# A recommendation tower on one core: steps of 256 samples, and ten tables' halves held in SBUF

## The diff under test

A step is now 256 samples, two tiles and one unit, so there are eight steps. All ten tables' halves have a place in SBUF, and the stores and loads of `saved` are gone. A table lies as 125 partitions of 8 rows each instead of 8 chunks of 128 rows, and the one-hots are 125 x 256 in a ring of ten. The pairs of a tile are read back by 6 DMAs instead of 15. The last tile's scratch traffic is shared between the queues of SyncE, ScalarE and GpSimd. The rows of the gathers have 8 slots instead of 10, and the order of a step is rewritten.

```diff
-STEP = 512
+STEP = 256
-RESIDENT = [2, 5, 8]
-STREAMED = [n for n in range(NP) if n not in RESIDENT]
-RING = 2
+ONEHOT_RING = 10
-PAIR_READS = [[(r * LIST, LISTS_PER_CHUNK * c + r + 1, LIST) for r in range(LISTS_PER_CHUNK)]
-              + [(LISTS_PER_CHUNK * LIST, (13, 13 + CUT * (FEATURES + 1), 14)[c], CUT)] for c in range(CHUNKS)]
+PAIR_READS = [[(0, c + 1, LONG, LONG_STRIDE),
+               (LONG, (7, 7 + CUT * CUT_STRIDE, 14)[c], CUT, CUT_STRIDE)] for c in range(CHUNKS)]
-ROW_SLOTS = 10
+ROW_SLOTS = 8
...
+    if s == 0:
+        return picks[:2] + woven(picks[2:], turns(t) + turns(t + 1)[:1], 1) + prods_of(t) + turns(t + 1)[1:]
+    out = prods_of(t - 1) + woven(picks[:5], turns(t)[:3], 2)
+    out += woven(layers(s - 1), turns(t)[3:], 3) + picks[5:7] + [("y", s - 1, 0)] + woven(picks[7:], turns(t + 1)[:2], 1)
+    out += woven(prods_of(t), turns(t + 1)[2:], 2)
...
-        onehot = sb("onehot", [128, PICK_CHUNKS, STEP], f32r)
-        halves = sb("halves", [128, len(RESIDENT) + RING, PICK_CHUNKS, HALVES, DIM], f32r)
+        onehot = sb("onehot", [128, ONEHOT_RING, STEP], f32r)
+        halves = sb("halves", [128, NP, PICK_CHUNKS, HALVES, DIM], f32r)
...
-                if n in STREAMED:
-                    z = passing(0, n)
-                    sp.dma_start(saved[z, :, :, :, :], halves[:, slot_of(0, n), :, :, :].bitcast(fp32)
-                                 ).then_inc(halves_saved[z % RING], 16)
...
-                    if n in STREAMED and len(STREAMED) <= passing(s, n) + RING < STEPS * len(STREAMED):
-                        load_halves(passing(s, n) + RING)
...
-                split_unit(2 * s - 2)
-                make_onehots(s, 0)
-                weigh(2 * s - 2)
-                for n in range(1, 5):
+                for n in range(5):
                     make_onehots(s, n)
-                split_unit(2 * s - 1)
-                for n in range(5, NP):
+                split_unit(s - 1)
+                make_onehots(s, 5)
+                make_onehots(s, 6)
+                weigh(s - 1)
+                for n in range(7, NP):
                     make_onehots(s, n)
...
-                        last = nc.tensor.matmul(dst, halves[:, slot_of(s, n), c, half, :], onehot[:, c, :],
+                        last = nc.tensor.matmul(dst, halves[0:PICK_PART, n, c, half, :],
+                                                onehot[0:PICK_PART, (g * PICK_CHUNKS + c) % ONEHOT_RING, :],
```

More of the change, by code:

```diff
@@ L36 @@
 NP = 10
-PICK_ROWS = 1000
-PICK_CHUNKS = -(-PICK_ROWS // 128)
-LAST_ROWS = PICK_ROWS - (PICK_CHUNKS - 1) * 128
+PICK_ROWS, PICK_PART = 1000, 125
+PICK_CHUNKS = PICK_ROWS // PICK_PART
+PARTS = [(0, 112), (112, PICK_PART)]
 PICKED = [f for f in range(FEATURES) if ROWS[f] == PICK_ROWS][:NP]
@@ L62 @@
 CHUNKS = 3
[L63 to L66, removed]
-PAIR_READS = [[(r * LIST, LISTS_PER_CHUNK * c + r + 1, LIST) for r in range(LISTS_PER_CHUNK)]
-              + [(LISTS_PER_CHUNK * LIST, (13, 13 + CUT * (FEATURES + 1), 14)[c], CUT)] for c in range(CHUNKS)]
+LONG, LONG_STRIDE = 104, 7
+CUT, CUT_STRIDE = 13, 28
+PAIRS_PER_CHUNK = LONG + CUT
+PAIR_READS = [[(0, c + 1, LONG, LONG_STRIDE),
+               (LONG, (7, 7 + CUT * CUT_STRIDE, 14)[c], CUT, CUT_STRIDE)] for c in range(CHUNKS)]
 READS_PER_CHUNK = len(PAIR_READS[0])
-FLAT = 744
+FLAT = 768
 KC1 = 1 + CHUNKS
 NC1, NC2 = HIDDEN1 // 128, HIDDEN2 // 128
-UNIT_TILES = 2
+UNIT_TILES = TILES
 UNIT = UNIT_TILES * 128
@@ L111, in step_order @@
     picks = [("pick", s, n) for n in range(NP)]
[L112 to L128, removed]
-    if s == STEPS - 1:
[L130 to L134, removed]
+    if s == 0:
[3 more added lines that the diff above has]
+    out += woven(prods_of(t), turns(t + 1)[2:], 2)
+    if s == STEPS - 1:
+        out += prods_of(t + 1) + [("last", c, 0) for c in range(KC1)] + layers(s)[NC1:] + [("y", s, 0)]
     return out
@@ L149, in row @@
         return DIM + hi * (hi - 1) // 2 + lo
-    return [row(start + (FEATURES + 1) * i) for reads in PAIR_READS for _, start, n in reads for i in range(n)]
+    return [row(start + stride * i) for reads in PAIR_READS for _, start, n, stride in reads for i in range(n)]
 def build(nc, gather_ids, pick_ids, bottom_t, tables, w_bottom, w_pairs, b1, w2, b2, w3, out):
@@ L208, in build @@
         scratch = nc.dram_tensor("scratch", (TILES, QUADS, FLAT, GROUPS), fp32, kind="Internal").ap()
-        saved = nc.dram_tensor("saved", (len(STREAMED), 128, PICK_CHUNKS, HALVES, DIM), fp32, kind="Internal").ap()
         gids_loaded = sem("gids_loaded")
@@ L213, in build @@
         table_loaded = [sem(f"table_loaded{n}") for n in range(STAGES)]
-        halves_saved = [sem(f"halves_saved{n}") for n in range(RING)]
-        halves_loaded = [sem(f"halves_loaded{n}") for n in range(RING)]
         weights_loaded = sem("weights_loaded")
@@ L229, in build @@
         consts_ready = sem("consts_ready")
-        padded = sem("padded")
         high_ready = sem("high_ready")
@@ L244, in build @@
         scratch_written = sem("scratch_written")
+        last_scratch_written = sem("last_scratch_written")
         last_h1_full = sem("last_h1_full")
@@ L250, in build, with write_scratch, wait_written @@
         WEIGHT_LOADS = 4
[L252 to L267, removed]
-                dst = scratch[tile % TILES, g, 0:FEATURES * FEATURES, :].rearrange("(i j) m -> i j m", i=FEATURES)
-                queue.dma_start(dst, products[tile % 2][g:PROD_ROWS:QUADS, g, :, :]).then_inc(scratch_written, 16)
+        def write_scratch(queue, tile, quads, written):
+            for g in quads:
+                dst = scratch[tile % TILES, g, 0:FEATURES * FEATURES, :].rearrange("(i j) m -> i j m", i=FEATURES)
+                queue.dma_start(dst, products[tile % 2][g:PROD_ROWS:QUADS, g, :, :]).then_inc(written, 16)
+        def wait_written(queue, tile):
+            if tile < ALL_TILES - 1:
+                queue.wait_ge(scratch_written, (tile + 1) * (16 * QUADS))
+            else:
+                queue.wait_ge(last_scratch_written, 16 * QUADS)
         def read_scratch(queue, tile, c, loaded):
             by_quad = scratch[tile % TILES, :, :, :].rearrange("g f m -> g (f m)")
-            one_on = (FEATURES + 1) * GROUPS
-            for part, first, n in PAIR_READS[c]:
-                src = by_quad[:, first * GROUPS:first * GROUPS + n * one_on]
+            for part, first, n, stride in PAIR_READS[c]:
+                src = by_quad[:, first * GROUPS:(first + n * stride) * GROUPS]
                 src = src.rearrange("g (i x) -> i g x", i=n)[:, :, 0:GROUPS]
-                dst = x1[part:part + n, 1 + c, :].rearrange("d (g t m) -> d g t m", g=QUADS, t=UNIT_TILES)
+                dst = in_unit(x1[part:part + n, 1 + c, :])
                 queue.dma_start(dst[:, :, tile % UNIT_TILES, :], src).then_inc(loaded, 16)
-        def unit_columns(of_step, unit):
-            t = unit % (TILES // UNIT_TILES) * UNIT_TILES
-            return of_step.rearrange("d (g t m) -> d g t m", g=QUADS, t=TILES)[:, :, t:t + UNIT_TILES, :]
         def in_unit(cols):
@@ L293, in _ @@
             nc.gpsimd.memset(ident[:, :], 0.0).then_inc(ident_zero, 1)
-            nc.gpsimd.iota(row_id_i[:, :], pattern=[[128, PICK_CHUNKS]], base=0,
-                           channel_multiplier=1).then_inc(iota_ready, 1)
+            nc.gpsimd.iota(row_id_i[:, :], pattern=[[1, PICK_CHUNKS]], base=0,
+                           channel_multiplier=PICK_CHUNKS).then_inc(iota_ready, 1)
             pool.wait_ge(ident_zero, 1)
@@ L314, in _ @@
             for t in range(UNIT_TILES):
-                tile = ALL_TILES - UNIT_TILES + t
-                pool.wait_ge(scratch_written, (tile + 1) * (16 * QUADS))
+                tile = LAST_UNIT * UNIT_TILES + t
+                wait_written(pool, tile)
                 read_scratch(pool, tile, 1, last_pairs_loaded[t][1])
@@ L321, in load_table @@
             def load_table(n):
[L322 to L328, removed]
+                rows_of = tables[PICKED[n]].rearrange("(p c) d -> p c d", p=PICK_PART)
+                for p0, p1 in PARTS:
+                    sp.dma_start(staged[n % STAGES][p0:p1, :, :], rows_of[p0:p1, :, :]
+                                 ).then_inc(table_loaded[n % STAGES], 16)
             sp.dma_start(gids[:, :, :], gather_ids[:, :, :]).then_inc(gids_loaded, 16)
@@ L332, in _ @@
                 load_table(n)
-            for n in range(NP):
+            for n in range(NP - STAGES):
                 sp.wait_ge(low_ready, n + 1)
-                if n + STAGES < NP:
-                    load_table(n + STAGES)
-                if n in STREAMED:
-                    z = passing(0, n)
-                    sp.dma_start(saved[z, :, :, :, :], halves[:, slot_of(0, n), :, :, :].bitcast(fp32)
-                                 ).then_inc(halves_saved[z % RING], 16)
-                if n == NP - STAGES:
-                    sp.dma_start(w1_staged[0], w_bottom[0, :, :]).then_inc(w1_loaded[0], 16)
```

(96 more changed lines are left out.)

## The program it belongs to

```python
e = jnp.stack([tbl_f[ids[:, f]] for f in range(27)], axis=1)      # (2048, 27, 128)
x = jnp.einsum('bfd,bgd->bfg', e, e).reshape(2048, 27 * 27)[:, TRIL_IDX]
h = jnp.concatenate([bottom, x, bottom], axis=1)                  # 128 + 351 + 128 columns
h = jnp.maximum(h @ W_top1 + b_top1, 0.0)                         # 607 -> 512
h = jnp.maximum(h @ W_top2 + b_top2, 0.0)                         # 512 -> 256
y = h @ W_top3                                                    # 256 -> 1
```

## The kernel as it stood

| What | Before |
|---|---|
| median of 3 runs (lowest to highest) | 453.34 us (452.17 to 454.28) |
| profiled execution: its time, its span | 456.05 us, 454.2 us |
| busy: TensorE, GpSimd, VectorE, ScalarE | 379.1, 309.2, 184.0, 153.4 us |
| GpSimd's gathers waiting for TensorE | 0.6 us in all, 2 times |
| one-hots on VectorE | 320, 139.7 us busy |
| gathers on GpSimd | 272, 302.6 us busy |
| stores of halves (`saved<-halves`) | 7 of 1024 KB |
| loads of halves (`halves<-saved`) | 21 of 1024 KB |
| DMA traffic | 75.07 MB |

### One profiled run, no edit

One profiled execution on the slowest core, in us unless ns is written; L12 is line 12 of the kernel. 1 busy time (PEld: TensorE's weight loads), 2 busy tenths in 40 slices (PEclk: granted clock), 3 DMA queues, 4 the chain that ended last, 5 costly groups with the idle time before them and its releaser, 6 DMA issues.

```text
span 454.2 us, 6613 instructions
## 1 busy us (share of the span) xinstructions
PE 379.1 (83%) x2464; PEld 332.0 (73%) x2464; DVE 184.0 (41%) x438; ACT 153.4 (34%) x261; POOL 309.2 (68%) x289
## 2 busy tenths in 40 slices
PE   0949636579399999999999998999999999969836
PEld 0738425569298877898887777988977779959735
DVE  5749915000313998000428981004079850020210
ACT  2224402144243122454532222635421216432402
POOL 5889977777777777777777777777777877202020
PEclk9979959599689999999999999999999999997969
DMA  8999756434443978744447988444458823312020
GB/s 232 294 358 367 251 217 146 163 98 100 102 98 80 288 270 246 267 115 102 101 102 209 289 280 257 156 101 107 98 159 239 315 99 95 74 40 48 0 49 2
DMA packets 62030, 75.07 MB, mean 165 GB/s; under 512 B 35837, under 2 KB 46607, under 8 KB 58414
## 3 DMA queue, kind: packets, MB, share of 16 engines
q10 hardware_dynamic: 9744, 33.04, 22.9%
q1 hardware_dynamic: 43230, 23.64, 18.8%
q0 software_dynamic: 9024, 17.96, 14.4%
HBM read 61.29 MB, written 13.32 MB: 164 GB/s over the span
## 4 chain that ended last, share of the span: by engine, by line
PE 49%; POOL 28%; issue 8%; DMA 6%; SPq 4%; ACT 3%; DVE 1%; DVEq 0%
POOL rows L308 28%; PE shared L630 19%; PE prods L712 14%; PE shared L641 7%; PE shared L663 5%; SPq L279 3%; PE turned L696 3%; DMA scratch<-products 2%; DMA rows<-in_tbl,gids 2%; PE prods L641 2%; SPq L269 1%; DMA x<-scratch 1%; DMA gids<-in_gather_ids 1%; ACT products L464 1%; PE shared L685 1%
## 5 line engine op out<-in xcount | busy, mean ns | idle before, releaser
L308 POOL DMA_INDIRECT rows<-in_tbl,gids x272 | 302.6, 1112 | 86.4 <-issue 82.0
L630 PE MATMUL shared<-onehot,halves 128*128 128x512 f32 x640 | 160.2, 407 | 20.7 <-DVE halves L509 10.9
L630 PEld LDWEIGHTS shared<-onehot,halves 128*128 128x128 f32 x640 | 122.0, 195 | 50.8 <-issue 18.7
L580 DVE TENSOR_SCALAR onehot<-pids,row_id 128x512 fp32r<-128x512 int32 x320 | 139.7, 497 | 23.7 <-PE shared L630 20.4
L712 PEld LDWEIGHTS prods<-features 128*108 128x108 f32 x1024 | 104.9, 182 | 8.0 <-issue 5.1
L712 PE MATMUL prods<-features 128*108 128x108 f32 x1024 | 107.5, 265 | 3.8 <-issue 2.2
L464 ACT COPY products<-prods 108x864 f32<-108x864 f32 x64 | 56.2, 878 | 57.0 <-PE prods L712 53.8
L696 PE MATMUL turned<-ident,rows 128*128 128x128 f32 x272 | 43.7, 284 | 33.0 <-DMA rows<-in_tbl,gids 31.6
L431 ACT COPY features<-shared 128x512 f32<-128x512 f32 x40 | 23.5, 586 | 118.0 <-PE shared L630 118.0
L696 PEld LDWEIGHTS turned<-ident,rows 128*128 128x128 f32 x272 | 33.2, 145 | 39.1 <-DMA rows<-in_tbl,gids 34.4
L562 DVE TENSOR_SCALAR hid<-hid,w_sb 128x256 f32<-128x256 f32 x8 | 3.1, 389 | 140.2 <-ACT hid L441 140.2
(11 more groups left out here) (24 smaller groups left out, 58.0 us busy)
## 6 DMA issues: line engine op xcount, KB each, us to landing
halves<-saved ACTq DMA_DIRECT2D x21, 1024.0 KB, 8.3
pids<-in_pick_ids ACTq DMA_DIRECT2D x40, 256.0 KB, 5.7
saved<-halves SPq DMA_DIRECT2D x7, 1024.0 KB, 8.0
scratch<-products SPq DMA_DIRECT2D x64, 91.1 KB
products<-in_tbl SPq DMA_DIRECT2D x10, 448.0 KB
rows<-in_tbl,gids POOLq DMA_INDIRECT x272
x<-scratch SPq DMA_DIRECT2D x184, 13.0 KB
x<-in_bottom_t SPq DMA_DIRECT2D x8, 128.0 KB, 3.2
```

The lines of the kernel that those rows point to most:

```text
L308: pool.indirect_dma_start(rows[:, q % ROW_SLOTS, j * DIM:(j + 1) * DIM], None, tables[f][:, :], bass.IndirectOffsetOnAxis(ap=gids[:, s, t ...
L580: nc.vector.tensor_scalar(onehot[:, c, :], pids[:, g % PIDS_RING, :], row_id[:, c:c + 1], None, ALU.is_equal).then_inc(onehot_ready, 1)
L630: last = nc.tensor.matmul(dst, halves[:, slot_of(s, n), c, half, :], onehot[:, c, :], start=(half == 0 and c == 0), stop=(half == HALVES - ...
```

## Expected

The prediction took GpSimd's issuing of row gathers to bound the kernel: gathers end near 370 us instead of 385, plus 35 us behind the last gather, sum 405 us. It predicted 406 us, range 390 to 427.

## Timing with the edit

Run time went up by 6.5%.

| What | Before | After |
|---|---|---|
| median of 4 executions | 453.81 us | 484.98 us |
| ratio to before (95% interval) | | 1.065 (1.056 to 1.075) |
| profiled execution: its time, its span | 456.05, 454.2 us | 485.0, 483.2 us |
| busy: TensorE, GpSimd, VectorE, ScalarE | 379.1, 309.2, 184.0, 153.4 us | 392.0, 288.7, 234.2, 161.1 us |
| DMA traffic | 75.07 MB | 45.80 MB |

The account below looks back on a forecast made before the run.

Parts of the forecast that it names:

- a step stays near GpSimd's 44 us: Mid-run: picks run at VectorE's pace, 2.5 to 3.0 us each, but a step stays near the 44 us of GpSimd's gathers.
- both terms: The forecast's sum: gathers end near 370 us, then 35 us follow to the end, 405 us together.
- priced the picks only: TensorE's work: hardly changes, 256 columns at 120 ns against 233 for 512, so 154 us against 149; 1.9 us a pick.
- What stands behind the last gathers: Kernel's end: 70 us falls to 35 with landing, as two-tile steps let TensorE start pair products earlier and keep up.
- the closing path: Kernel's end: 21 us from the last scratch write to the end, behind about 10 us of transposes and products.
- GpSimd at the start: From 12 to 60 us: some 27 us lost to full DMA engines; 17 given back without stores, as table loads stay.
- VectorE's pace: Picks: 640 one-hots at an estimated 310 to 370 ns, so 2.5 to 3.0 us a pick on VectorE.
- the way to slower that it named: Picks: one-hots cost 425 ns, ten-chunk ring limits run-ahead, steps take 50 us, giving 460 us; slower overall had chance 0.06.

## Review

### Why the prediction was wrong

The forecast was 406 us, faster; the kernel took 485 us, slower. The main cause of the loss is that the shorter step exposes the round trip of the pair products through DRAM: the layers stand only five picks behind the products that they need. With the same transfers and the same order on TensorE, but each unit reading the pairs of the unit before, so that no layer waits for a trip under way, the kernel took 451.0 us instead of 485.0, against 453.8 before. With the layers moved behind six and eight picks, and the right pairs, it took 466.3 and 459.3 us. The trip itself did not grow: two tiles in series, from the start of the first tile's last eviction to the end of the split, took 24.7 us in the changed kernel's step and 29 us at the end of the kernel before (380.0 to 409.1 us), where it was not hidden either.

**The step that failed: "a step stays near GpSimd's 44 us".** The prediction let GpSimd's gathers bound the kernel and TensorE keep up with them. The span is the time to the second tile's products, seven steps, and the rest: 66.1 + 7 x 55.4 + 29.1 = 483 us. With 44 us a step the same sum gives 403 us, near the forecast, so the step, short by 11.4 us seven times, makes up the miss. In the prediction's own sum both terms fell with it: the last gather started at 418.4 us, where the gathers were to end near 370, and 64.8 us followed it, where 35 were forecast. Of one step of 55.6 us in mid-run:

- 44 to 47.2 us was there to be read before. The chain of the kernel before has TensorE nearly alone in it from 177 to 380 us, and a step of 512 samples took 94.4 us there (from 236.39 to 330.79), so 47.2 us for 256. The prediction priced the picks only, and never added up TensorE's other work.
- 47.2 to 49.65 us is what remains when the round trip is hidden: the split of x1, the layers' input, into halves, which VectorE does behind its one-hots, makes TensorE wait 1.5 us. The rest, under 1 us, was not taken apart; by the two times per matmul, 160 at 120 ns against 80 at 233, the 256-column picks account for some 0.6 us of it.
- 49.65 to 55.6 us is the exposed round trip, 6 us. The wait is 6.0 instead of 1.5 us, and the first 36 layer matmuls behind it took 6.00 instead of 4.55 us, since the granted clock fell to 0.71 in the wait and was 0.72 in the 6 us behind it.

**What stands behind the last gathers.** The prediction counted 70 us there and took them for lag that a finer order cuts to 35. Counted from the start of the last gather it was 64.8 us before and 64.8 us in the changed kernel, and 61 to 65 us in all four variants: no order tried here shortened it. In the changed kernel TensorE's work fills most of the first 42 us of it, the layers of the unit before last, five picks and two tiles' products until 460.5 us; the closing path takes the rest. TensorE doesn't keep up, since even without the exposed trip it takes 47 us or more for 256 samples, against GpSimd's 44. GpSimd waits for it, 51.9 us from 100 to 440 us where it had waited 0.6 in all; with the round trip hidden it waits 15.6 us, from 100 to 420 us.

**GpSimd at the start: right.** The prediction gave back 17 us there for the stores that went. From 12 to 60 us 38 gathers got out instead of 16, and 22 x 1.3 = 28 us. The first pair products start at 56.8 us instead of 86.1. Some of it is lost to the layout of the tables: in pieces of 4 KB they held up the indices of the fifth pick, issued at 14.84 us, for 19.9 us. With pieces of 512 bytes such loads landed in 5.1 to 8.5 us, the products start at 49.2 us and the kernel takes 477.0 us. The Trainium skill, DMA: Bandwidth & Descriptors, section "Queues, rings and completion order", says that each DMA engine takes turns between its queues a whole packet at a time. The 13.8 against 4.0 us that VectorE waited for indices would agree with that, if larger pieces mean a longer turn; no run separates this from other effects of the layout.

**VectorE's pace: not the cause, but next in line.** The prediction estimated 310 to 370 ns for a one-hot, and the way to slower that it named, 425 ns with little run-ahead, gave 460 us. In the changed kernel 34 one-hots in a row took 9.28 us, 273 ns each, and the 30 beside the five picks 9.43 us, 314 ns each; VectorE waited 142.7 us for TensorE between 100 and 440 us. Only when the wait for the round trip shrank or went did VectorE enter the chain: with the layers behind eight picks 54 one-hots in a row took 16.73 us, 310 ns each, the split stood behind them, and one-hots are 26% of the chain.

**What was not looked at: the distance between a transfer and its use.** TensorE showed no wait for the scratch in mid-run of the kernel before, and the prediction has the trip in its closing path alone. It cost nothing in mid-run because 25.9 or 68.5 us of other work stood between a unit's products and its layers. In the changed kernel the trip takes 16 us from the second tile's eviction (239.3 us) to its split (255.1 us), and five picks with their turns are 11 us, until 249.2 us. The Trainium skill, DMA: Bandwidth & Descriptors, section "Two DMAs through the same engine are not ordered", says that a DMA that reads what another wrote must wait for that one's completion. So the legs can't overlap for one tile: in the trace each set of writes is followed by 3.85 or 4.43 us of landing before the reads are issued.

Left open: how much of the last 2.4 us a step would go if VectorE split x1 earlier or ran further ahead was not tried. The new pair reads and the eight row slots were not undone alone.

### What to carry to other kernels

Before a step is made smaller, list each transfer that is written and read back, and count the work that stands between its producer and its consumer: a shorter step shortens that cover (here from 25.9 us or more to 11), and the trip stays. Add up every engine's work for one new step from the rows, not only the part that the diff touches; a long tail behind the last gathers may be another engine's work, which a finer order need not shorten. When a wait is taken away by order, look at once at the engine that comes next, here VectorE, which does its split in program order.

### What the runs showed of the hardware

- The mean time of an instruction is not its rate. One-hots of 256 columns show a mean of 371 ns in the changed kernel, and 34 in a row took 9.28 us, 273 ns each, since they overlap. The rate is no constant either: 54 in a row beside eight picks took 310 ns each. Why it differs is open.
- A wait can cost TensorE more than its length. In the changed kernel the granted clock is 1.00, the level of 2.4 GHz, while TensorE works before the wait; over the 6.0 us of the wait its mean is 0.71 and over the 6 us behind it 0.72, between the levels of 1.2 and 2.4 GHz, and the first 36 layer matmuls take 6.00 us. With the reads one unit behind, the wait is 1.5 us, the clock stays at 1.00 and the same 36 take 4.55 us. With the layers behind eight picks the wait is 1.9 us, the clock behind it 0.72, and the 36 take 6.02 us: most of what separates that variant's step (51.6 us) from the one with lagging reads (49.65 us).
- A load of 128 KB took 19.9 us to land beside table loads in 4 KB pieces; with the tables in pieces of 512 bytes such loads in the first 60 us took 5.1 to 8.5 us.
